# Attention values rounded by one fp16 product, key sums from a column of ones, and a key bias and two context slabs loaded at other places

**Trace summary.** The page is one execution under the profiler, slowest core; times in us unless marked ns, Lnnn a source line. Parts: engine busy times, 40 slices in busy tenths (PEclk is TensorE's granted clock), DMA queues, the critical chain, the costliest instruction groups (busy, mean ns, idle before and its releaser), DMA issues.

```text
span 637.5 us, 11698 instructions; the slowest of 8 cores (627.3 to 637.5 us)
## 1 busy us (share of the span) xinstructions
PE 584.8 (92%) x4343; PEld 318.8 (50%) x4343; DVE 424.4 (67%) x729; ACT 392.5 (62%) x695; POOL 262.0 (41%) x253
## 2 busy tenths in 40 slices
PE   5987999999999799999999999678999999998896
PEld 2664545464575344444444454334555555555442
DVE  1366555141214449898998998968899999997541
ACT  4145342752543465877877778431899999998631
POOL 2000010000060004545454455463799998999400
PEclk9999997999999999999999999969999999999999
DMA  8962460019930312544535543682344444449002
GB/s 225 277 166 73 116 150 0 2 32 242 226 68 15 117 49 73 178 160 150 200 135 177 184 145 136 168 236 81 105 124 110 124 113 119 123 104 349 19 15 88
DMA packets 51337, 82.51 MB, mean 129 GB/s; under 512 B 6046, under 2 KB 38207, under 8 KB 51282
## 3 DMA queue, kind: packets, MB, share of 16 engines
q1 hardware_dynamic: 51282, 81.77, 44.3%
HBM read 62.98 MB, written 18.49 MB: 128 GB/s over the span
## 4 chain that ended last, share of the span: by engine, by line
PE 61%; issue 18%; DVE 11%; DMA 5%; POOL 3%; ACT 2%; SPq 0%; POOLq 0%; ACTq 0%; DVEq 0%
PE banks L1381 24%; PE banks L1730 11%; PE banks L1764 6%; DVE x_largest L1886 3%; PE banks L1391 3%; PE banks L1775 2%; PE banks L628 2%; DMA w_down<-in_f_w_down 2%; PE banks L623 2%; PE banks L77 2%; DMA k_parts<-k_part 2%; DVE x_r8T L1900 2%; PE banks L637 2%; PE banks L342 1%; POOL x_feature L1149 1%
## 5 line engine op out<-in xcount | busy, mean ns | idle before, releaser
L1381 PE MATMUL banks<-k_wkv,k_ctx 128*125 128x512 f32 x384 | 170.4, 593 | 1.3 <-ACT banks L1444 1.3
L1844 ACT ACTIVATE x_steps<-banks,x_bias,q_pair_scale 112x1000 uint16<-112x1000 f32 x96 | 113.7, 1184 | 29.6 <-PE banks L1730 25.4
L1886 DVE TENSOR_REDUCE x_largest<-banks 112x1 f32<-112x500 f32 x192 | 122.8, 674 | 13.0 <-PE banks L1730 11.8
L1730 PE MATMUL banks<-x_kS,q_qS 96*112 96x500 bf16 x384 | 113.3, 391 | 3.7 <-DVE x_largest L1886 3.6
L1381 PEld LDWEIGHTS banks<-k_wkv,k_ctx 128*125 128x125 f32 x384 | 69.5, 188 | 78.8 <-issue 78.6
L1519 POOL TENSOR_TENSOR k_k<-k_scale,k_whole 125x1536 f32<-125x1536 f32 x15 | 42.1, 2809 | 101.5 <-DVE k_whole L1564 98.5
L1878 POOL TENSOR_SCALAR values<-x_v_steps 125x256 f16<-125x256 f32 x72 | 77.6, 1078 | 6.3
L1873 POOL TENSOR_TENSOR x_v_steps<-values,k_row 125x256 f32<-125x256 f32 x96 | 68.4, 723 | 20.6 <-DVE values L1911 19.8
L1516 POOL TENSOR_TENSOR k_part<-k_rest,k_part 128x750 bf16<-128x750 f32 x30 | 47.3, 1578 | 39.2 <-ACT k_part L1464 35.5
L1764 PE MATMUL banks<-ident,x_steps 112*128 112x112 bf16 x768 | 53.8, 213 | 6.7 <-DVE x_r8T L1900 3.8
L1764 PEld LDWEIGHTS banks<-ident,x_steps 112*128 112x128 bf16 x768 | 44.0, 99 | 28.7 <-issue 13.4
(11 more groups left out here) (289 smaller groups left out, 867.2 us busy)
## 6 DMA issues: line engine op xcount, KB each, us to landing
x_kS<-k_parts SPq DMA_DIRECT2D x47, 375.0 KB, 3.6
k_parts<-k_part SPq DMA_DIRECT2D x45, 375.0 KB, 2.8
k_ctx<-in_all_ctxT SPq DMA_DIRECT2D x16, 750.0 KB, 4.8
w_in<-in_f_w_in SPq DMA_DIRECT2D x20, 384.0 KB
w_down<-in_f_w_down SPq DMA_DIRECT2D x20, 192.0 KB
w_in<-in_f_w_in SPq DMA_DIRECT2D x10, 352.0 KB
w_in<-in_f_w_in SPq DMA_DIRECT2D x6, 512.0 KB
w_down<-in_f_w_down SPq DMA_DIRECT2D x10, 176.0 KB
```

The costliest lines, as they stand in the source:

```text
L1381: last = nc.tensor.matmul(self.kv_ps[t // 2 % self.PAIR_RING][:, t % 2, :], self.ctx[s % self.CTX_RING][:, c, j * KP:(j + 1) * KP], self.w ...
L1730: return self.P.nc.tensor.matmul(bank, self.queries.qS[:, g // self.NC, :], slot[:, at:at + KC], start=True, stop=True)
L1844: nc.scalar.activation(self.steps[g % 2][:, 0:self.CHUNK].rearrange("p (k n) -> p k n", k=2), self.score_ps[g % 2], ACT.Exp, bias=self.bia ...
L1886: nc.vector.tensor_reduce(self.largest[:, p % 2, 2 * c + k:2 * c + k + 1], self.first_bank(g, k), X_AXIS, ALU.max).then_inc(self.max_done, 1)
```

**Starting point.**

| | before |
|---|---|
| median of 3 runs | 638.82 us |
| the profiled execution: its own time, and the span of its slowest core | 637.5 us (spans of the cores 627.3 to 637.5 us) |
| PE (TensorE) busy | 584.8 us, 92% |
| DVE (VectorE) busy | 424.4 us, 67% |
| ACT (ScalarE) busy | 392.5 us, 62% |
| POOL (GpSimd) busy | 262.0 us, 41% |
| DMA queue q1 | 81.77 MB, 44.3% of the engines' time |

**Task.**

```python
# third attention, 16 heads of 16
q, k = feature_map(q), feature_map(k)            # where(x > 0, x + 1, exp(x))
kv_summary = einsum('bhsd,bhse->bhde', k, v)
k_sum = k.sum(axis=-2)
z = 1.0 / (einsum('bhld,bhd->bhl', q, k_sum)[..., None] + EPS)
attn = einsum('bhld,bhde->bhle', q, kv_summary) * z
# fourth attention: every row attends to all 8 * 1500 context rows
q, k = fq_sym(q, -1), fq_sym(k, -1)              # rounded to steps of max/127
v = fq_sym(v, 2)                                 # one scale for each column of v
attn = fq_unsigned(softmax(einsum('bhqd,bhkd->bhqk', q, k)), -1)
out = einsum('bhqk,bhkd->bhqd', attn, v)
```

**Patch.**

- The bias of the first attention's keys no longer counts among the loads that TensorE waits for; ScalarE, which adds it, waits for it with the constants.
- In the third attention each value tile has a column of ones behind every 64 columns, so a product of the features with it gives the key sum in the same bank; a tile's summary is four products of 64 x 65 in place of two of 128 x 128. GpSimd's running sum and the four products with a vector of ones are gone. On tiles 8 to 11 VectorE copies the values and adds the positive part to the exponential straight from PSUM; before, ScalarE did the copies and GpSimd the addition.
- SyncE issues the first two slabs of the context ahead of the last pair of weights of the third MoE stage, not behind it.
- In the fourth attention the scale row is multiplied by 2^-24, so that GpSimd's product, written as fp16, is rounded to whole steps by the write. The second operation (GpSimd's on three chunks of four, VectorE's on the fourth) is gone. The rounded values go into a ring of four small buffers, so GpSimd waits for the product of four chunks before; they stood in place of the values before.

```diff
@@ -259,6 +259,8 @@
                     sp.wait_ge(self.keys.row_ready, 1)
                 elif r == self.SHARED + 1:
                     sp.wait_ge(self.x3.score_done, self.x3.EARLY_FREE)
+            if g == self.early_pairs - 1:
+                self.keys.first_loads(sp)
             wait(sp, P.up_done, through)
             wait(sp, P.down_done, through)
             w_in, w_down = self.buffers(g)
@@ -580,7 +582,7 @@
         sp.dma_start(self.wk[:], dram["x0_wk"].rearrange("(c p) n -> p c n", p=128)).then_inc(self.wk_loaded, 16)
         ctxT = dram["own_ctxT"].rearrange("(c p) t -> p c t", p=128)
         sp.dma_start(P.ctxT[:, :, 0:KC], ctxT[:, :, 0:KC]).then_inc(self.wk_loaded, 16)
-        sp.dma_start(self.bk[:], dram["x0_bk"]).then_inc(self.wk_loaded, 16)
+        sp.dma_start(self.bk[:], dram["x0_bk"]).then_inc(P.consts_loaded, 16)
...
-        pe.wait_ge(self.wk_loaded, 3 * 16)
+        pe.wait_ge(self.wk_loaded, 2 * 16)
...
-        act.wait_ge(self.wk_loaded, 3 * 16)
+        act.wait_ge(P.consts_loaded, 4 * 16)
...
+    GROUP, GROUPS = 64, 4
...
-        self.sum_ps = P.ps[:, 7, 256:512].rearrange("p (h d) -> p h d", h=2)
-        self.ksum_ps = P.ps[:, 4, 0:2]
+        self.sum_ps = P.ps[:, 7, 256:256 + 2 * (self.GROUP + 1)].rearrange("p (h d) -> p h d", h=2)
...
+        self.pos, self.fk = (s.sb(n, [KP, self.RING, D]) for n in ("feature_pos", "feature"))
+        self.v = s.sb("feature_v", [KP, self.RING, self.GROUPS, self.GROUP + 1])
...
@@ -1045,7 +1048,9 @@
             wait(pe, self.v_taken, n)
             wait(pe, self.k_taken, n)
         else:
-            pe.wait_ge((self.k_taken, self.v_taken)[w], n - 1)
+            pe.wait_ge((self.k_taken, self.v_taken)[w], max(n - 1, self.EARLY))
+            if w == 0:
+                wait(pe, self.fk_by_vector, n - 1 - self.EARLY)
...
-        pe.wait_ge(self.fk_done, n + 1)
+        r, size = n % self.RING, self.GROUP
+        if n < self.EARLY:
+            pe.wait_ge(self.by_pool, n + 2)
+        else:
+            pe.wait_ge(self.fk_by_vector, n - self.EARLY + 1)
         pe.wait_ge(self.v_taken, n + 1)
-        for h in range(2):
-            last = self.P.nc.tensor.matmul(self.sum_ps[:, h, :], self.fk[:, n % self.RING, h * 128:(h + 1) * 128], self.v[:, n % self.RING, h * 128:(h + 1) * 128],
+        for x in range(self.GROUPS):
+            h, at = x // 2, x % 2 * size
+            last = self.P.nc.tensor.matmul(self.sum_ps[at:at + size, h, :], self.fk[:, r, x * size:(x + 1) * size], self.v[:, r, x, :],
                                            start=False, stop=(n == KN - 1), skip_group_check=True)
         last.then_inc(self.sum_done, 1)
...
         self.summarise(pe, KN - 2)
         P.keep_busy(4, 0)
         self.summarise(pe, KN - 1)
-        pe.wait_ge(self.fsum_done, KN)
+        P.keep_busy(4, 0)
         pe.wait_ge(self.fq_ready, 1)
-        for h in range(2):
-            for n, f in enumerate((self.fsum[:], self.fk[:, (KN - 1) % self.RING])):
-                last = nc.tensor.matmul(self.ksum_ps[:, h:h + 1], f[:, h * 128:(h + 1) * 128], self.ones[:], start=(n == 0), stop=(n == 1), skip_group_check=True)
-        last.then_inc(self.sum_done, 1)
-        P.keep_busy(4, 0)
         pe.wait_ge(self.sum_read, 1)
...
         nc, r = self.P.nc, n % self.RING
         act.wait_ge((self.v_done if n < self.EARLY else self.k_done), n + 1)
         wait(act, self.sum_done, n - self.RING + 1)
-        wait(act, self.fsum_done, n - self.RING + 2 if n >= self.RING else 0)
-        nc.scalar.activation(self.pos[:, r], self.kv_bank(n, 0), ACT.Relu)
+        if n < self.EARLY:
+            nc.scalar.activation(self.pos[:, r], self.kv_bank(n, 0), ACT.Relu)
         nc.scalar.activation(self.fk[:, r], self.kv_bank(n, 0), ACT.Relu, scale=-1.0).then_inc(self.k_taken, 1)
 
...
             self.take_k(act, n)
             self.exponential(act, n)
-            self.take_v(act, n)
...
     def gpsimd(self, pool):
         nc = self.P.nc
-        nc.gpsimd.memset(self.fsum[:], 0.0).then_inc(self.fsum_done, 1)
-        for n in range(KN):
+        nc.gpsimd.memset(self.v[:, :, :, self.GROUP:], 1.0).then_inc(self.by_pool, 1)
+        for n in range(self.EARLY):
             r = n % self.RING
             pool.wait_ge(self.exp_done, self.exps(n))
-            nc.gpsimd.tensor_tensor(self.fk[:, r], self.fk[:, r], self.pos[:, r], ALU.add).then_inc(self.fk_done, 1)
-            if n < KN - 1:
-                pool.wait_ge(self.fk_done, n + 1)
-                pool.wait_ge(self.fsum_done, n + 1)
-                nc.gpsimd.tensor_tensor(self.fsum[:], self.fsum[:], self.fk[:, r], ALU.add).then_inc(self.fsum_done, 1)
+            nc.gpsimd.tensor_tensor(self.fk[:, r], self.fk[:, r], self.pos[:, r], ALU.add).then_inc(self.by_pool, 1)
 
     def vector(self, dve):
         P, nc, link = self.P, self.P.nc, self.P.link
+
+        def values(n):
+            dve.wait_ge(self.v_done, n + 1)
+            wait(dve, self.sum_done, n - self.RING + 1)
+            nc.vector.tensor_copy(self.v[:, n % self.RING, :, 0:self.GROUP], self.by_group(self.kv_bank(n, 1))).then_inc(self.v_taken, 1)
+
+        def feature(n):
+            at = self.fk[:, n % self.RING]
+            dve.wait_ge(self.exp_done, self.exps(n))
+            nc.vector.scalar_tensor_tensor(at, self.kv_bank(n, 0), 0.0, at, ALU.max, ALU.add).then_inc(self.fk_by_vector, 1)
         self.norm.vector(dve)
-        link(nc.vector.memset(self.ones[:], 1.0))
+        nc.vector.memset(self.summary[:], 0.0)
+        values(self.EARLY)
         dve.wait_ge(self.q_done, 1)
         nc.vector.tensor_scalar(self.lq[:], self.q_ps, 0.0, None, ALU.min).then_inc(self.q_low, 1)
         link(nc.vector.tensor_scalar(self.fq[:], self.q_ps, 0.0, None, ALU.max))
+        feature(self.EARLY)
+        values(self.EARLY + 1)
         dve.wait_ge(self.q_exp, 1)
         nc.vector.tensor_tensor(self.fq[:], self.fq[:], self.eq[:], ALU.add).then_inc(self.fq_ready, 1)
-        dve.wait_ge(self.sum_done, KN + 1)
+        feature(self.EARLY + 1)
+        for n in range(self.EARLY + 2, KN):
+            values(n)
+            feature(n)
+        dve.wait_ge(self.sum_done, KN)
         dve.wait_ge(self.loaded, 16 * self.N_LOADS)
+        for t in range(2):
+            at = slice(t * self.GROUP, (t + 1) * self.GROUP)
+            nc.vector.tensor_tensor(self.summary[at, :, at], self.sum_ps[at, :, 0:self.GROUP], self.block_mask[at, at].unsqueeze(1).broadcast_to([self.GROUP, 2, self.GROUP]), ALU.mult)
         for h in range(2):
-            nc.vector.tensor_tensor(self.summary[:, h, :], self.sum_ps[:, h, :], self.block_mask[:], ALU.mult)
-            last = nc.vector.tensor_scalar(self.ksum_blk[:, h, :], self.block_mask[:], self.ksum_ps[:, h:h + 1], None, ALU.mult)
+            last = nc.vector.tensor_scalar(self.ksum_blk[:, h, :], self.block_mask[:], self.sum_ps[:, h, self.GROUP:], None, ALU.mult)
         last.then_inc(self.sum_read, 1)
...
+    def load_slab(self, sp, s):
+        r = s % self.CTX_RING
+        wait(sp, self.kv_done, self.TILES * (s - self.CTX_RING + 1))
+        sp.dma_start(self.ctx[r][:], self.P.dram["all_ctxT"][s].rearrange("p (c t) -> p c t", c=KT)).then_inc(self.ctx_in[r], 16)
+
+    def first_loads(self, sp):
+
+        sp.wait_ge(self.P.x_done, 6)
+        for s in range(self.CTX_RING):
+            self.load_slab(sp, s)
+
     def sync(self, sp, x3):
         def load(s):
...
-        sp.wait_ge(self.P.x_done, 6)
-        for s in range(self.CTX_RING):
-            load(s)
...
-        nc.scalar.activation(self.row[:], self.vscale_ps[0:KP, 256:256 + D], ACT.Copy).then_inc(self.row_ready, 1)
+        nc.scalar.activation(self.row[:], self.vscale_ps[0:KP, 256:256 + D], ACT.Copy, scale=x3.STEP).then_inc(self.row_ready, 1)
...
-    V_AHEAD, BY_VECTOR = 3, 4
+    V_RING = 4
...
-        self.v8 = keys.values[0:KP].bitcast(FP16).rearrange("p (n h x d) -> p n h x d", h=self.PAIRS, x=2, d=2 * HD)[:, :, :, 0, :]
-        self.v_steps = [s.sb(f"v_steps{r}", [KP, self.TILES, 2 * HD]) for r in range(2)]
+        self.v8 = [s.sb(f"v8_{r}", [KP, self.TILES, 2 * HD], FP16) for r in range(self.V_RING)]
...
-            self.wait_rounded(pe, g)
+            pe.wait_ge(self.v8_done, g + 1)
...
                 row = i % self.GROUPS * 2 * HD
-                last = nc.tensor.matmul(self.sums_ps[row:row + 2 * HD, p % self.HALF], self.v8[:, c * self.TILES + i, p, :], self.r8T[g % self.STEPS_RING][:, i * S2:(i + 1) * S2].bitcast(FP16),
+                last = nc.tensor.matmul(self.sums_ps[row:row + 2 * HD, p % self.HALF], self.v8[g % self.V_RING][:, i, :], self.r8T[g % self.STEPS_RING][:, i * S2:(i + 1) * S2].bitcast(FP16),
                                         start=(c == 0 and i < self.GROUPS), stop=(c == self.NC - 1 and i >= self.TILES - self.GROUPS), skip_group_check=True)
...
         P, nc = self.P, self.P.nc
         pool.wait_ge(self.keys.row_ready, 1)
         for g in range(self.PAIRS * self.NC):
```

(54 more changed lines are left out.)

**Outcome.** New time over old: 0.9849, so faster.

| | before | after |
|---|---|---|
| median of four runs | 638.7 us | 629.27 us |
| ratio to before | | 0.9849, 95% interval 0.9802 to 0.9896 |
| the profiled execution, spans of the cores | 627.3 to 637.5 us | 620.3 to 627.1 us |
| GpSimd busy on the slowest core | 262.0 us | 174.2 us |

The kernel became faster by 9.4 us, 1.5%. Some executions of every kernel here take some per cent longer, with a lower granted clock on one die; medians count them, while ratios and times quoted one by one leave them out. The traces are cut by stage here. Each stage ends with VectorE's write of x, or with the last instruction named; the table has the median of the eight cores and, behind it, the lowest and the highest.

The account below looks back on a forecast made before the run. The prediction took TensorE to set the pace in the last attention. Its terms, 1.0 + 1.9 + 2.8 + 2.0 = 7.7 us off 638.8 us, gave 631 us, with a range of 627 to 636 us.

Parts of the forecast that it names:

- Start: First attention: TensorE's first matmul no longer waits for the 1 KB key bias and starts an estimated 1.0 us earlier.
- Third attention: Third attention: about 1.1 us of waiting for GpSimd's chain and the 0.80 us ones product go, 1.9 us.
- Third MoE stage: Third MoE stage: slabs sent ahead cut 40% of the 7.0 us wait for the last down weights, 2.8 us.
- Last attention: Fourth attention: TensorE sets the pace, idling 2.7 of 130 us ahead of score products; fewer VectorE operations give 2 us.
- The rival: VectorE's eight new last-tile operations and the value ring of four cost more than the loads save: 641 us; no separate chance.

**Why the prediction was right, and where its terms were not.**

The main cause of the 9.4 us, and somewhat less than half of it, is the one VectorE operation that the change takes away from every fourth chunk of the last attention: 3.4 us between cores whose granted clock stayed at 1.00, 4.4 us between the medians. The column of ones in the third attention gave 2.4 us, and the context slabs issued ahead of the weights 2.3 us on the slowest core. From the first to the last exponential the last attention took 155.5 us before and 151.1 us after (medians of the cores; 154.5 us on the two undisturbed cores before). With a like operation put back into the changed kernel, its result used by nobody, the stage took 154.0 us and the kernel 633.65 us (ratio to before 0.991, where the change alone has 0.985). With the operation left out of the kernel before on 23 of its 24 chunks, which then take the values of the chunk ahead of them, the stage took 151.1 us on seven cores of eight. With GpSimd's second operation put back on three chunks of four, the stage stayed at 151.1 us and the kernel at 628.91 us.

The forecast was faster by 7.7 us, to 631 us with a range of 627 to 636 us. It is 629.27 us, so the direction, the range and the forecast of a change within 2% hold. Its four terms hold less well, and their errors went in both directions, 1.0 and 0.5 us too much, 0.5 and 2.4 us too little; that the sum came within 2 us is in part luck.

- **Start, 1.0 us forecast, 0 measured.** The forecast took the 1 KB key bias out of TensorE's first wait and let the whole chain start that much earlier. TensorE did start earlier by 0.81 us on the slowest core (6.90 us for 7.71 us). On that core the first five fp32 products before, and the first six after, are issued 0.8 to 1.0 us apart, most of them taking 1041 ns, and the later ones 0.42 us apart at 582 ns. The two spacings, 0.83 and 0.42 us, have the ratio of the two levels of 1.2 and 2.4 GHz, though the records show a granted clock of 1.00 there; that the first products ran at the lower level is read from the spacing alone. The Trainium skill, TensorE: Matmul & The Clock Gate, section What's actually happening, says that the array runs at 1.2 GHz when cold and at 2.4 GHz once it has been busy; the trace agrees, with 0.83 and 0.42 us. The full pace came at 12.0 us before and 12.7 us after. The earlier start was spent at the slower pace, and the 24 products ended at 20.1 us before and 20.0 us after. On core 0 a second limit stood behind the first: it started at 5.71 us for 7.37 us and had the full pace at 9.0 us, but its ninth product waited until 12.60 us for the next part of the context, and its products ended at 19.57 us, before 19.48 us. The step that failed is that a wait shortened at the head of a chain shortens the chain: the slower pace and the next load took the gain back.
- **Third attention, 1.9 us forecast, 2.4 measured.** The forecast had GpSimd's running sum delay the last two tiles by 1.1 us and the products with a vector of ones follow with 0.80 us. The mechanism held: with the column of ones alone, and VectorE's share given back to ScalarE and GpSimd, the stage kept all of its gain. VectorE's share, which the forecast named as part of the cause, was not needed. The 1.1 us does not follow from its rows: the products ahead ended at 183.61 us (182.43 and 1.18) and tile 10 started at 184.37 us, a wait of 0.76 us. The wait was mis-sized even so. From the start of the products of tiles 8 and 9 to the start of the last tile's it took 3.43 us before (182.43 to 185.86 us) and 1.82 us after (181.86 to 183.68 us), 1.6 us less. From there to VectorE's first operation on the summary it took 1.54 us before (to 187.40 us) and 0.50 us after (to 184.18 us), 1.0 us less; VectorE's work on the summary took 0.3 us back (0.94 us, then 1.24 us). The new products are themselves cheaper, which the forecast left out: those of two tiles, up to the next projection, took 0.89 us before and 0.61 us after.
- **Third MoE stage, 2.8 us forecast, 2.3 us on the slowest core and 0.1 us or less on four.** The forecast read the 7.0 us from issue to landing of the last down weights as a wait, and took 40% of it. TensorE idled 2.06 us of them; the rest lay under the products of earlier pairs, so the 2.8 us was more than there was to win. The cause itself holds: with the slabs issued behind the weights 9 of 24 cores were late in this stage, with them ahead none of 40. What it is worth for the whole was not resolved: with the slabs behind the weights again, single executions took 628.9, 629.6 and 630.9 us, the changed kernel's 628.8, 628.9 and 629.7 us.
- **Last attention, 2.0 us forecast, 4.4 measured (3.4 between undisturbed cores).** The step that failed is the cap: the forecast took the 2.7 us that TensorE idled ahead of the scores in 130 us as all there was. VectorE was nearly as full as TensorE: 121.15 us busy of 130, TensorE 125.50. VectorE's maxima waited for scores (6.5 us) and TensorE's scores for maxima (2.5 us), so each engine's work is in the other's way. An operation of 0.31 us in the mean on every fourth chunk, 0.63 us in eight chunks, lengthened eight chunks by 0.33 us (24 chunks took 39.35 us before, 39.17 us with a like operation put back, 38.35 us without). Over the 82 chunks that have maxima beside them that is 3.4 us. TensorE's idle time ahead of the scores fell by 2.0 us only, while two more chunks of 1.6 us each went through in the same 130 us (82 for 80). The profile's ends of matmuls are modelled, and this is a reason to trust the count of chunks more than the idle time; that the ends are what hides the rest was not tested.

The operation put back cost 2.9 us of these 3.4 us. The other 0.5 us is what GpSimd did to the old one: on the undisturbed cores three of VectorE's 24 roundings took 468 to 481 ns where most took 283 ns, each while GpSimd's own rounding of 1.07 us ran.

The last 1.0 us, between 154.5 and 155.5 us, lies in the clock. Six of the eight cores before had a stretch of about 10 us in this stage with a granted clock of 0.61 to 0.83: three cores in its first 10 us, four near its end, one of them in both (158.7 us). At the start of the stage such a stretch stands in 4 of the 16 cores of the two kernels with VectorE's operation, and in 6 of the 48 cores without it; near the end in 5 of 16 and in none of 48. So part of this may belong to the operation too. It was not tested, and one trace of each kernel does not tell it from chance.

The rival, 641 us, did not come: the third attention took 19.9 us with VectorE's eight operations and without them, and GpSimd, tied to TensorE by the ring of four, was done with the values about 5 us before TensorE took them, where it had been 8 us before.

**What to carry to other kernels.**

In a pipelined stage look for the engines that wait for each other, and not only for the one with the highest busy share. Here a small operation removed from the second-fullest engine (6.0 us in 130) shortened every 24 chunks by 1.0 us, while 61 us in 130 removed from GpSimd, which runs ahead, showed nowhere. Read such a gain from the time of a fixed number of iterations, not from idle time. A transfer's time from issue to landing in the chain is an upper bound; what can be won is the idle time at the instruction that waits for it. A constant column beside the data can take a reduction into a product that runs anyway, and with it a serial chain on a slow engine.

**What the runs showed of the hardware that was not expected.**

- TensorE's first products ran at the lower pace (1041 ns each, 582 ns later; the first of all 1202 ns) while the clock records show 1.00. The windows of core 5 after the change, whose start was the earliest at 5.34 us, have 7 products in the 5 us from 7 us on and 14 in the 5 us from 13 us on. Columns: busy us and count of each engine, granted clock, DMA share, GB/s.

```profile
7.00:12.00 5.00, 4.67 (x7) 1.69 (x5) 1.88 (x8) 3.98 (x8) 0.00 (x0) 1.00 0.92 268
13.00:18.00 5.00, 5.00 (x14) 2.25 (x12) 0.00 (x0) 1.99 (x3) 0.00 (x0) 1.00 0.99 310
```

- GpSimd's product, fp32 in and fp16 out, took 724 ns, as long as with fp32 out (723 ns): the rounding by the write cost no time.
- VectorE and GpSimd lengthened each other's operations between SBUF and SBUF. With VectorE's operation put back, GpSimd's product took up to 1166 ns and 773 ns in the mean of the stretch (core 4), without it 731 ns at most; in the kernel before, VectorE's rounding took 283 ns alone and up to 481 ns beside GpSimd's. VectorE's maxima, which read PSUM, took 675 ns beside a GpSimd that was busy for 118.8 us of 130 and beside one that was busy for 57.7 us. The Trainium skill, SBUF — State Buffer, section Who interferes with whom, says that a VectorE instruction with at most one SBUF input, outside the two-port modes, does not contend with GpSimd, and that one in such a mode blocks it or is blocked; both halves agree with these numbers, though no run here shows in which mode VectorE's operation ran.
- The key bias, 1 KB, took 5.9 us from issue to landing behind 756 KB on the same queue.
